# Residual loaded in eight separate megabytes, V of the first head pair in three parts, first bias rows in steps

### What does this kernel compute?

```python
qkv = (x @ Wqkv.T + bqkv).reshape(b, s, h, 3 * hd)
content = einsum('bhik,bhjk->bhij', q, k) / scale
rp = einsum('bhik,rk->bhir', q, Wr) + br          # 257 relative offsets
pos = take_along_axis(rp, clip(j - i, -128, 128) + 128)
out = einsum('bhij,bhjk->bhik', softmax(content + pos), v)
x = x + out                                       # on _layernorm(x)
# feed-forward, on _layernorm(x):
x = x + shared_experts(2) + routed_experts(16, top 4, gated)   # 1024 -> 512 -> 1024, gelu
```

### Which lines change?

The eight loads of the residual stood together on SyncE's queue, ahead of the bias rows of group 1. Now one of them is issued behind the band table of group 0, and the others one at a time in groups 2, 6, ..., 26, two groups before the pair whose output is added to it. The V load of pair 0, in 28 and 4 blocks, becomes three loads of 16, 12 and 4 blocks, with a semaphore each, of which the first is issued when 16 blocks of V are stored. The waits for V move into `tensor_pv`. The four operations of the first bias rows, done together at unit 11 of the last slab, are spread over units 11 to 14. ScalarE does one exponential on a single element ahead of attention.

```diff
+    def sync_x_own(E, c):
+        if c:
+            E.wait_ge(d_xo, 16 * c)
+        E.dma_start(out=x_own[:, c * 2048:(c + 1) * 2048],
+                    in_=xT.ap()[c * 128:(c + 1) * 128, 0:2048]).then_inc(d_xo, 16)
...
         sync_e_store(E, 1)
-        E.wait_ge(t_v, 64)
-        for c in range(8):
-            E.dma_start(out=x_own[:, c * 2048:(c + 1) * 2048],
-                        in_=xT.ap()[c * 128:(c + 1) * 128, 0:2048]).then_inc(d_xo, 16)
         sync_e_rows(E, 1)
         sync_pos(E, 0)
+        E.wait_ge(t_v, 64)
+        sync_x_own(E, 0)
         sync_e_store(E, 2)
...
             sync_q_rows(E, g + 1)
             sync_e_rows(E, g + 1)
+            if g % 4 == 2 and g < 28:
+                sync_x_own(E, g // 4 + 1)
             sync_pos(E, g + 1)
...
+        E.wait_ge(d_vst[0], 16 * 8)
+        E.wait_ge(d_vst[1], 16 * 8)
+        gpsimd_v_load(E, 0, 0, 16, d_va[0])
         E.wait_ge(t_v, 48)
...
-        gpsimd_v_load(E, 0, 0, 28)
+        gpsimd_v_load(E, 0, 16, 28, d_va[1])
...
-        gpsimd_v_load(E, 0, 28, 32)
+        gpsimd_v_load(E, 0, 28, 32, d_va[2])
...
     def tensor_pv(E, c):
         g, i, kc = c // NKC, c % NKC, kc_at(c)
+        ch = g // 4
+        va = vaug[ch % 2]
+        if c < NKC and kc in (5, 16, 28):
+            E.wait_ge(d_va[(5, 16, 28).index(kc)], 32)
+        if c % (4 * NKC) == 0 and ch:
+            E.wait_ge(d_v[ch % 2], 32 * ((ch + 1) // 2))
...
             if c >= 2:
-                if (c - 2) % (4 * NKC) == 0:
-                    p = (c - 2) // (4 * NKC)
-                    E.wait_ge(d_v[p % 2], 32 * (p // 2 + 1) + (32 if p % 2 == 0 else 0))
                 tensor_pv(E, c - 2)
...
-        if g == 0:
-            E.wait_ge(d_xo, 8 * 16)
+        if g % 4 == 0:
+            E.wait_ge(d_xo, 16 * (g // 4 + 1))
...
                         E.wait_ge(s_nq, 4)
-                        vector_bias_rows(E, 0)
...
+                if s_i == 7 and 11 <= u < 15:
+                    vector_bias_rows(E, 0, [u - 11])
...
+        E.activation(scal[0:1, 20:21], ones_bf[0:1, 0:1], AF.Exp)
```

More of the change, by code:

```diff
@@ L198, in build_program @@
     d_v = sems("d_v0 d_v1")
+    d_va = sems("d_va0 d_va1 d_va2")
     d_q = sems("d_q0 d_q1")
@@ L345, in gpsimd_k_load, with gpsimd_v_load @@
                         in_=k_hbm.ap()[ch, hh * 64:(hh + 1) * 64, :]).then_inc(d_k[ch % 2], 16)
-    def gpsimd_v_load(E, ch, lo, hi):
+    def gpsimd_v_load(E, ch, lo, hi, sem):
         va = vaug[ch % 2].rearrange("p (k c) -> p k c", c=192)
@@ L352, in gpsimd_v_load @@
                                     [[D, 128], [128 * D, hi - lo], [1, 64]])
-                        ).then_inc(d_v[ch % 2], 16)
+                        ).then_inc(sem, 16)
     def gpsimd_program(E):
@@ L393, in gpsimd_program @@
             gpsimd_k_load(E, ch)
-            gpsimd_v_load(E, ch, 0, 32)
+            gpsimd_v_load(E, ch, 0, 32, d_v[ch % 2])
         for th in range(2):
@@ L481, in tensor_pv @@
         g, i, kc = c // NKC, c % NKC, kc_at(c)
-        va = vaug[(g // 4) % 2]
+        ch = g // 4
[4 more added lines that the diff above has]
+            E.wait_ge(d_v[ch % 2], 32 * ((ch + 1) // 2))
         for hh in range(2):
@@ L764, in vector_ln, with vector_bias_rows @@
                     E.drain().then_inc(v_xln, 1)
-    def vector_bias_rows(E, blk):
+    def vector_bias_rows(E, blk, steps=range(4)):
         lo, hi = blk * 512, (blk + 1) * 512
         ET = f32c[0:64, lo:hi]
[L770 to L777, removed]
+        for k in steps:
+            if k == 0:
+                E.tensor_scalar(ET, sqn[:, lo:hi], scal[0:64, 18:19], scal[0:64, 5:6],
+                                ALU.mult, ALU.add)
+                E.drain()
+            elif k == 1:
+                E.tensor_sub(ET, edg[:, lo:hi], ET)
+                E.drain()
+            elif k == 2:
+                E.tensor_copy(ebf[:, lo:hi], ET)
+                E.drain()
+            else:
+                E.tensor_sub(ebf[:, 2048 + lo:2048 + hi], ET, ebf[:, lo:hi])
+                E.drain().then_inc(v_e, 1)
     def vector_finish(E, g):
```

### What does the profiler show before the change?

How to read it: one execution, slowest core, us unless ns; L and a number is a source line. 1 busy time by engine, 2 the same in 40 slices (tenths; PEclk the granted TensorE clock), 3 DMA queues, 4 the chain that set the end, 5 groups by cost and what they waited for, 6 DMA issues and landing times.

```text
span 2551.4 us, 37133 instructions; the slowest of 8 cores (2540.6 to 2551.4 us)
## 1 busy us (share of the span) xinstructions
PE 2419.3 (95%) x11860; PEld 1054.8 (41%) x11860; DVE 1445.5 (57%) x2411; ACT 1351.8 (53%) x1603; POOL 135.4 (5%) x142
## 2 busy tenths in 40 slices
PE   2999997899999999999999989999999999999999
PEld 0333442344444444444444434444444444444444
DVE  3555573555555555555555676666666555556656
ACT  2433432699999999999999972131311112111111
POOL 3000011000000000000000000000000000000000
PEclk8999998899999999999999999999999999999999
DMA  9332325524242424242323234445444466466454
GB/s 193 102 100 91 101 82 148 175 76 108 76 109 76 109 76 109 76 109 75 103 74 92 76 50 63 75 81 97 79 79 75 74 142 104 75 92 94 75 90 100
DMA packets 188349, 240.91 MB, mean 94 GB/s; under 512 B 9634, under 2 KB 142050, under 8 KB 186116
## 3 DMA queue, kind: packets, MB, share of 16 engines
q0 software_dynamic: 64784, 98.80, 23.8%
q1 hardware_dynamic: 123380, 139.74, 18.3%
HBM read 257.02 MB, written 63.50 MB: 126 GB/s over the span
## 4 chain that ended last, share of the span: by engine, by line
PE 87%; DVE 4%; DMA 3%; DVEq 3%; ACT 2%; issue 1%; SPq 0%; ACTq 0%
PE SP L421 52%; PE OB L421 14%; PE OA L421 13%; PE PP L421 8%; DMA big<-e_hbm 1%; DVE edgt L795 1%; DVEq L797 1%; DVE big L905 1%; DMA f32c<-brpad 0%; DMA k_hbm<-bfc 0%; ACT f32c L1095 0%; DMA e_hbm<-f32s 0%; DMA bfc<-gate_hbm 0%; DVEq L842 0%; SPq L276 0%
## 5 line engine op out<-in xcount | busy, mean ns | idle before, releaser
L1137 ACT ACTIVATE bfc<-SP 128x1024 bf16<-128x1024 f32 x1024 | 997.1, 1023 | 85.5 <-PE SP L421 73.1
L421 PE MATMUL SP<-big 66*128 66x512 bf16 (+4 forms) x3008 | 784.0, 353 | 9.0 <-ACT bfc L1137 5.5
L421 PE MATMUL SP<-big,f32s 128*128 128x512 bf16 x2880 | 639.6, 380 | 16.1 <-ACT f32c L1095 6.5
L1095 ACT ACTIVATE f32c<-SP 128x512 f32<-128x512 f32 x256 | 152.5, 597 | 666.7 <-PE SP L421 641.4
L421 PEld LDWEIGHTS SP<-big,f32s 128*128 128x128 bf16 x2880 | 280.8, 98 | 359.8 <-issue 25.3
L421 PEld LDWEIGHTS SP<-big 66*128 66x128 bf16 (+1 forms) x3008 | 245.6, 97 | 414.3 <-issue 320.0
L421 PE MATMUL OA<-bfc,f32s 128*128 128x512 bf16 x1024 | 391.5, 382 | 24.6 <-DVE edgt L795 14.0
L421 PE MATMUL OB<-bfc,f32s 128*128 128x512 bf16 x1024 | 389.8, 381 | 6.9 <-DVE edgt L796 6.9
L905 DVE TENSOR_TENSOR big<-f32c,bfc 128x512 bf16<-128x512 f32 x256 | 175.8, 692 | 259.1 <-ACT f32c L1095 244.9
L914 DVE TENSOR_TENSOR x_own<-x_own,SP 128x512 f32<-128x512 f32 x288 | 194.2, 686 | 69.1 <-PE SP L421 67.6
L421 PE MATMUL PP<-big,x_own 128*128 128x512 bf16 x768 | 180.7, 383 | 17.2 <-DVEq L764 17.2
(11 more groups left out here) (145 smaller groups left out, 1800.5 us busy)
## 6 DMA issues: line engine op xcount, KB each, us to landing
f32s<-wupT POOLq DMA_DIRECT2D x36, 1024.0 KB, 14.6
rp_hbm<-f32s SPq DMA_DIRECT2D x32, 1024.0 KB, 4.4
big<-rp_hbm SPq DMA_DIRECT2D x32, 768.0 KB, 5.6
big<-wdnT POOLq DMA_DIRECT2D x18, 1024.0 KB, 10.1
f32s<-wdnT POOLq DMA_DIRECT2D x18, 1024.0 KB, 10.5
big<-q_hbm SPq DMA_DIRECT2D x64, 256.0 KB, 4.7
x_own<-xT SPq DMA_DIRECT2D x4, 2048.0 KB, 11.0
big<-xT SPq DMA_DIRECT2D x4, 2048.0 KB, 9.6
```

The lines of the kernel that those rows point to most:

```text
L421: return E.matmul(dst, lhsT, rhs, start=start, stop=stop, skip_group_check=True)
L1095: E.activation(dst, UP[u % 2], AF.Gelu).then_inc(s_u, 1)
L1137: E.activation(pch[c % 4], SP[c % 2][:, :], AF.Exp).then_inc(s_exp, 1)
```

### How fast was the old version?

| | before |
|---|---|
| time, median of 3 runs | 2551.49 us (2550.34 to 2716.82) |
| the profiled execution: time | 2552.97 us |
| span of its slowest core | 2551.4 us (cores: 2540.6 to 2551.4) |
| PE, ACT, DVE, POOL busy | 95%, 53%, 57%, 5% |
| ACT exponentials, 128x1024 | 1024, mean 1023 ns |
| chain that ended last | PE 87%, DVE 4%, DMA 3%, DVE queue 3%, ACT 2% |

### Did it help?

Run time stayed within half a per cent, down by 0.41%.

The changed kernel took 2542.64 us (median of 10 runs) beside 2552.52 us for the kernel before: ratio 0.9959, 95% interval 0.9950 to 0.9967, so about 10 us faster. Both kernels have some executions that are slower at a lower granted clock (up to 2815.05 and 2874.20 us), and the ratio leaves these out. That is within 2%, as forecast, but the forecast was 25 us. The profiled execution took 2543.05 us; its slowest core spans 2541.5 us (cores 2532.2 to 2541.5).

The account below looks back on a forecast made before the run. TensorE was taken to wait where attention begins, with attention behind it one exponential after another, so gains reach the end. 10.2 + 9.9 + 8 + 2 - 5 = 25 us gave 2526 us, range 2515 to 2543.

Parts of the forecast that it names:

- two waits of TensorE: Where attention begins: waits for the last part of V (10.2 us) and group 1's bias rows (9.9 us) both go.
- 8 us of low clock would come back: From 460 to 480 us, 11 us of work took 20 at low clock; less 0.9 us wait, 8 us return.
- The loss at the first bias rows: Before the first scores: bias rows finished three V blocks later, their store and read may hold scores, about 5 us lost.
- The hold by VectorE: Where projections end: bias rows in steps remove most of VectorE's longest hold of 2.4 us, winning 2 us.
- The later megabytes should cost nothing: In attention: the later residual megabytes come two groups early and should cost nothing.
- The strongest way to the other side: Late first bias rows over 10 us, early V load delaying K stores, pos table behind residual stalling pairs: together 2556 us.
- the early load of V held up stores of K: In the projections: the earlier V load holds up K stores; one part of the 2556 us case, not sized separately.

### Why was the prediction wrong?

The sum was 25 us and 10 were measured (ratio 0.9959): 10.2 and 9.9 us for two waits of TensorE where attention begins, one for V and one for the bias rows of group 1, 8 us of low clock behind them and 2 us of holds by VectorE, less 5 us for first bias rows that come later. That the waits go was right; that the clock recovers was not, and other terms were off in size.

**The main cause of the gain** is that eight megabytes of residual no longer stand ahead of small transfers where attention begins. With the residual's loads moved alone, group 0 ended at a mean of 475.2 us over the cores instead of 485.0, 9.8 of the 13.7 us that the whole change wins there (471.3). With V loaded in three parts alone it ended at 485.0, not earlier: the wait for V went, and the wait for the bias rows of group 1 grew from 7.4 to 16.6 us. So moving the residual out of the queue is what pays, and taking V's wait away gains nothing as long as the wait for the bias rows stands behind it. That V's wait too was due to the residual is right only in part: with the residual's loads moved alone, 4.9 of its 8.4 us were still there, and these went only with the change as a whole.

**The step that failed most: 8 us of low clock would come back.** The prediction had TensorE at half clock because of the two waits, and took its recovery for granted once they were gone. Taken without the waits of over 0.8 us, group 0 (the first of the 32 parts of attention) lasted 43.9 us before and 44.3 us after (means over the cores, 61.9 less 18.0 and 48.0 less 3.7), where a later group takes 32.6 to 32.9. Outside those waits the granted clock was 0.50 for a mean of 21.3 us of group 0 before and 22.5 after. Nothing came back, since two shorter waits took the place of the long ones and the clock fell behind each: first the first scores wait for the bias rows of group 0 (5.7 us behind the last V addition), later the position products of group 1 wait for VectorE's buffer (3.7 us). Of these, the drop behind the second wait is that wait's: when it was taken away in a kernel whose first bias rows were a constant, group 0 ended 7.0 us earlier, 3.2 of wait and 3.8 of clock, with no second drop on seven of the eight cores. The drop behind the first is not that wait's alone: with the first bias rows constant there was no wait for them, TensorE was held there for only 1.7 us by VectorE's last additions and 0.8 us by the first exponentials, and the clock still fell, for a mean of 9.8 us. Why so short a hold is enough stays open.

**A wait that the prediction did not have: 3.7 us.** VectorE keeps the position products in one buffer, and those of group 1 may be written only when the store of group 0's has landed, 6.11 us on the slowest core. Before, TensorE waited for the bias rows of group 1 until after that, and no wait for the store shows. With the residual moved alone it shows on every core (2.8 to 3.2 us).

**The waits were sized by the slowest core.** 10.2 and 9.9 us are its waits; the means over the 8 cores were 8.4 and 7.4, so 15.9 us were there instead of 20.1. Each core works by itself, and which of them ends last changed.

**The loss at the first bias rows was right:** 5 us forecast; the first scores stood 1.6 us behind the last V addition before and 5.7 after, 4.1 us. **The hold by VectorE was put too low:** 2 us forecast, 3.9 measured at the last V addition (421.5 to 417.6). With V's part alone the last addition came 1.4 us earlier, and with the residual's alone 0.5; that the rest comes from spreading the bias operations is likely, but was not run alone. The prediction also left out the wait for the first exponential, 2.1 us before and 0.4 after.

Together, in means over the cores: 8.4 + 7.4 + 2.1 - 3.7 - 0.4 from the first scores to the end of group 0, 3.9 - 4.1 ahead of them, 13.6 us, where the traces show 13.7. Of these, 2.2 us are lost again in groups 1 to 29, and another 2.2 behind attention, which is within the scatter there.

**"The later megabytes should cost nothing" was right,** though attention did give back 2.2 us: with the residual moved alone groups 1 to 29 took 947.9 us (before 947.8), and with the seven megabytes cut to a 32nd in the changed kernel they took 950.8, no less than the 950.0 with all of them. The 1.0 us that remain on undisturbed cores have another cause, left open. Two cores lost 7.3 and 4.2 us against the kernel before, in single groups of 33.1 to 36.4 us. On the first of them VectorE waited 14.20 us for the band table of group 24 and copied out group 23's output late; TensorE was held for 4.00 us and had a low clock for 6.8 us behind it. With the megabytes cut, a core lost time in the same two groups (34.09 and 35.55 us), again behind a late band table, so the residual's loads are not needed for it; what made the table late was not tried.

The strongest way to the other side, named as 2556 us, did not come about: the late bias rows held the start by 4.1 us and not over 10, and no group was held regularly by a residual load. Whether the early load of V held up stores of K was not looked at by itself.

### What carries over to other kernels?

Move large transfers that are needed late out of the queue in front of small ones that are needed now, and count waits that hide behind one another together: here the wait for V, taken away alone, brought nothing as long as the other stood. After taking a long wait away, ask what was being waited for in its shadow (here the store that frees a single buffer), and do not count on low clock coming back while any wait is left in the stretch; two short ones cost as much clock as two long ones here, and holds of 1.7 and 0.8 us were enough for a drop. Size waits as means over the cores, not by the slowest core's, and look for the scatter between two executions before reading a difference of 2 us.

### What did the runs show of the hardware that was not expected?

A short hold was enough for the low clock, and the low clock outlived it. The changed kernel's slowest core in stretches of 2 us (busy time of TensorE, its weight loads, VectorE, ScalarE and GpSimd, each with the number of instructions, then granted clock, DMA share, GB/s):

```profile
442.00:444.00 2.00, 0.68 (x4) 0.17 (x2) 1.68 (x4) 1.85 (x2) 0.00 (x0) 1.00 1.09 228
444.00:446.00 2.00, 0.00 (x0) 0.00 (x0) 1.02 (x2) 0.00 (x0) 0.00 (x0) 1.00 0.39 81
446.00:448.00 2.00, 1.34 (x4) 0.58 (x5) 1.62 (x7) 0.00 (x0) 0.00 (x0) 0.51 0.26 50
448.00:450.00 2.00, 2.00 (x6) 0.75 (x5) 1.32 (x6) 1.02 (x1) 0.00 (x0) 0.50 0.82 216
...
456.00:458.00 2.00, 2.00 (x6) 0.76 (x5) 1.03 (x5) 1.02 (x1) 0.85 (x1) 0.50 0.06 21
458.00:460.00 2.00, 2.00 (x7) 0.71 (x6) 1.66 (x4) 1.02 (x1) 0.96 (x1) 0.58 0.74 231
460.00:462.00 2.00, 1.98 (x10) 0.70 (x8) 0.20 (x1) 1.91 (x2) 1.94 (x3) 1.00 1.14 220
```

TensorE stood for 4.0 us; when it went on, the granted clock was 0.50, the lower of its two levels (1.2 GHz), and it stayed there from 446 to 458 us, although TensorE shows as busy throughout from 448 us on, and was 1.00 (2.4 GHz) again at 460. In that time ScalarE did one exponential in 2 us and not two. The Trainium skill (TensorE: Matmul & The Clock Gate, Part 1) describes a gate with a half and a full level that goes by how busy TensorE has been; the levels 0.50 and 1.00 agree with it. Over the eight cores the clock stayed low for a mean of 12.2 us after the end of this wait (8.2 to 15.0), behind waits of 2.9 to 4.3 us. In the kernel before it stayed low for a mean of 10.4 us (3.6 to 17.0) after the end of the wait for the bias rows of group 1, which was 4.5 to 9.9 us long. That a wait of half the length leaves the whole loss in place is what the forecast lacked. And with the first bias rows constant, the same two holds of 1.7 and 0.8 us on every core had a low clock behind them that lasted under 4 us on one core and nearly 14 on three: what a drop costs on one core says little of the next.
